# Rows for the scan's transposes: a ScalarE copy and split matmuls, or DMA copies and plain transposes

## The chip, the cores and the metric

The kernel runs on one core of a Trainium2 chip. A core has TensorE (PE; matmuls, with weight loads listed as PEld), VectorE (DVE), ScalarE (ACT), GpSimd (POOL) and SyncE (SP), which here only issues DMAs. The engines run their own instruction streams and wait for one another through semaphores. The metric is the device time of one execution in microseconds (us). Runs of this kernel spread over about half a per cent.

## The reference

Two layers over `x` of 8 batches × 256 tokens × 128 features. Layer 0 adds a selective state-space block and a mixture of 8 experts to its input; layer 1 adds a retention block and a mixture of 16 experts. Only the state-space block of layer 0 is touched here. Cut to what matters:

```python
X_main = silu(conv(Xn @ W_up1.T) + conv_b)             # [b, l, 256]: here xm
pp     = X_main @ W_ll.T + b_ll
delta  = softplus(pp[..., :256])
Bm, Cm = pp[..., 256:272], pp[..., 272:]               # N = 16 states
A_bar  = exp(delta[..., None] * A)
U      = X_main[..., None] * (A_bar - 1) / A * Bm      # delta cancels
H      = A_bar * H + U                                 # a scan over the 256 tokens
Y      = (C * H).sum(states) * silu(Xn @ W_up2.T)
x      = x + Y @ W_down.T + b_down
```

## The kernel before

The work stands in one program with hand-written order for each engine; semaphores carry all dependencies. It has three parts: an opening (norms, convolution, projections, and a search for the top tokens of each expert), the **scan stage** over the 8 batches, and then the experts and layer 1.

**Opening.** PE runs `widen(j)` and `steps(j)` (L1349, L1380) for four chunks `j` of 512 tokens: matmuls of 512 columns for the convolution (L1364), the gate (L1368) and `delta` (L1394). Between them stand the counts of the search, `rank` (L1338): DVE prepares a comparison, PE counts it with a matmul of ones (L1106), DVE reads the count and prepares the next. There are 15 such counts, and after them counts of ties (L1113, L1116, L1118). ScalarE turns the chunks into `xm` and `gate` (L1845, L1848).

**Scan stage.** For a batch, `xm` of 256 tokens × 256 features (two halves `h` of 128 partitions) is needed with tokens on partitions, in three windows `q` of 2 × 44 tokens that overlap by one token. `STARTS = (0, 43, 85)` are their first tokens; the second piece of a window lies 128 tokens on. PE makes them in `turn(b, q)` (L1124): a matmul against the identity of 64 columns of `xcur` for each `h` and `j`. `xcur` (L112) is a copy of one batch of `xm` with a zero column ahead and behind. ScalarE makes it in `rows_now(b)` (L1749): once in the opening for batch 0, and at step 2 of batch b for batch b+1. `pro1a` turns windows 0 and 1, `pro1b` multiplies the batch by the B and C weights (L1154) and turns window 2, then signals `pro_x`. ScalarE takes the results out of PSUM in `pro_a` (L1759) and signals `pro_xe`; PE goes on with `pro2` (L1167), ScalarE with `btok` (`pro_b`, L1770).

The turned windows `xT` are the weights of `fill(b, par, u)` (L1203), which multiplies them by a band matrix made from B. Its eight results per batch feed two scan steps each on DVE (L571); a product with C on POOL (L2117) or, in a few steps, DVE (L525); and sums on PE (`y_pair`, L1213). PE works through `main(b)` (L1293) in this order: `fill` 2, `y_pair`, **`pro1a(b+1)`**, `fill` 3, `y_pair`, **`pro1b(b+1)`**, `fill` 4, `y_begin`, `y_pair`, `pro2(b+1)`, `fill` 5 and so on, down to `fill` 0 and 1 of the next batch and `pro3`. So the prologue of batch b+1 runs inside batch b. For batch 0 it runs in the opening: `pro1a(0)` and `pro1b(0)` stand in `widen(3)` after its first four convolution matmuls, `pro2(0)` after the next four.

**SP's queue** is one list in order. In the opening it loads weights, then, as soon as `blank` is zero, fills eight expert buffers of 1 MB (L931) and the image of the bands (L935, 17 DMAs) from SBUF into DRAM. After them comes `c_spread(b)` (L959) for each batch: it waits for `pro_xe`, writes C to DRAM (L966), passes B through DRAM into bands (`bands_through`, L949 and L957) and reads C back to all partitions (L977, two DMAs of 1 MB), which POOL's products wait for. A DMA's issue returns when it is queued; an engine's later instructions wait behind it until then.

Of the kernel before, what the change touches and what calls it, by code (L numbers as in the profile page):

```python
# [75 lines left out]
def layer_pair(nc, x, cf, mask_d, bits_i, bits_f, cols, conv_t, w_up1, w_up2, w_ll, a_log, a_log_t, w_down,  # L76
               wr0, w1_0, w2_0, b2_0, wq, wk, wv, wg, wo, wr1, br1, w1_1, w2_1, b_1, out):
    ctx = ExitStack()
    with ctx:
# [3 lines left out]
        def sem(name):  # L83
# [28 lines left out]
        xcur = sb("xcur", [P, NH2, XW])  # L112
# [13 lines left out]
        ekt = sb("ekt", [P, SLOTT * E1])  # L126
# [100 lines left out]
        xsT = sb("xsT", [P, 2, P])  # L227
# [45 lines left out]
                 "bw_done bd_in0 bd_in1 xcur_ready rest_ready sp_ps sp_free pro_x pro_xe pro_bt pro_bte bd_ready ld_p brow_ps brow_sb bias_in dg_ready "  # L273
# [65 lines left out]
        def later(k, n):  # L339
            return not isinstance(k, int) or k >= n  # L340
# [549 lines left out]
        def _(sp):  # L890
# [67 lines left out]

            def c_spread(b):  # L959
# [12 lines left out]
                for k in range(2):  # L972
                    if b > 1:
                        sp.wait_ge(S["z_pool"], by_pool(b - 2, 8 * k + 7))
                        if by_dve(b - 2, 8 * k + 7):
                            sp.wait_ge(S["z_dve"], by_dve(b - 2, 8 * k + 7))
                    sp.dma_start(cbc[par][:, 2048 * k:2048 * (k + 1)], crows[par, 2048 * k:2048 * (k + 1)].partition_broadcast(P)  # L977
                                 ).then_inc(S[f"c_in{par}{k}"], 16)

            c_spread(0)  # L980
# [84 lines left out]
        def _(pe):  # L1065
# [58 lines left out]
            def turn(b, q):  # L1124

                for h in range(NH2):
                    o = M0[:, q * DI + h * P:q * DI + (h + 1) * P] if q < 2 else M1[:, h * P:(h + 1) * P]
                    for j in range(2):
                        at = STARTS[q] + P * j
                        m = pe.matmul(o[64 * j:64 * j + 64, :], xcur[:, h, at:at + 64], ident[:, :], start=True, stop=True,  # L1130
                                      skip_group_check=True)
                return m

            def pro1a(b):

                pe.wait_ge(S["xcur_ready"], b + 1)
# [7 lines left out]
            def pro1b(b):  # L1144
# [8 lines left out]
                for h in range(NH2):  # L1153
                    pe.matmul(M1[:, L:2 * L], wbc[:, h, :], xcur[:, h, 1:1 + L], start=(h == 0), stop=(h == NH2 - 1),  # L1154
                              skip_group_check=True)
# [528 lines left out]
        def _(act):  # L1684
# [64 lines left out]
            def rows_now(b):  # L1749

                if later(b, 1):
                    act.wait_ge(S["pro_x"], b)
                else:
                    act.wait_ge(S["psd_free"], 4 + 2)
                    act.wait_ge(S["pool_link"], 5)
                act.sem_inc(S["waits_past"], 1)
                nc.scalar.activation(xcur[:, :, 1:1 + L], xm[:, :, bass.ds(b * L, L)], ACT.Copy).then_inc(S["xcur_ready"], 1)

# [25 lines left out]
            def main(b, par, more):  # L1784
                for s in range(16):
# [19 lines left out]
                    if more:  # L1805
                        if s == 2:
                            rows_now(b + 1)
# [32 lines left out]
            for j in range(NC):  # L1840
# [18 lines left out]
                if j == 0:  # L1859
                    rows_now(0)  # L1860
# [176 lines left out]
        def _(pool):  # L2037
# [7 lines left out]
            link(nc.gpsimd.memset(xcur[:, :, :], 0.0))  # L2045
# [247 lines left out]
```

## Time and profile before

| what | value |
|---|---|
| median of 3 runs | 565.35 us (562.91, 565.35, 565.52) |
| the profiled execution | 563.26 us, of which its span 561.4 us |
| PE busy | 501.7 us, 89% of the span |
| DVE busy | 405.5 us, 72% |
| POOL busy | 366.9 us, 65% |
| ACT busy | 326.6 us, 58% |

The span is what the trace covers; about 1.9 us of the execution lie around it. Matmuls are pipelined: one that is listed with 273 ns of busy time may start 55 ns after the one before. What a group of matmuls costs on PE is therefore read from the start of the group to the start of the next group.

### The profile page before, as it was taken

What the parts mean: (1) busy time and instruction counts of PE and PEld (TensorE: products, weight loads), DVE (VectorE), ACT (ScalarE), POOL (GpSimd) and SP (SyncE); (2) the same over time, 40 slices, a digit from 0 to 9 for tenths busy, and PEclk for the clock granted to TensorE, in tenths of its full rate; (3) what the DMA queues carried; (4) which work ended last, traced back from release to release, by engine and by line L of the source; (5) the groups of instructions that cost most, each with busy time, mean ns of one, the idle gap of its engine ahead of it and who ended that gap; (6) DMA issues with size and microseconds to landing.
All of it is one profiled execution on the core that took longest, in us unless ns stands there. A gap on an engine that the chain in (4) does not pass through costs nothing.

```text
span 561.4 us, 14195 instructions
## 1 busy us (share of the span) xinstructions
PE 501.7 (89%) x4743; PEld 359.5 (64%) x4744; DVE 405.5 (72%) x1007; ACT 326.6 (58%) x794; POOL 366.9 (65%) x333
## 2 busy tenths in 40 slices
PE   2999987869999999999899999896799899999980
PEld 0733445546667676666566776453567899999970
DVE  6456649898989999999982345588676766666664
ACT  2687679757898988987234335056755444444420
POOL 3278685778799999999786777602667145455550
PEclk9999996879999999999999999997999899999995
DMA  7899923070642615527526546797111222222107
GB/s 222 141 181 346 295 90 90 8 289 5 218 137 94 229 20 219 148 100 245 170 58 178 175 151 204 214 369 259 44 47 55 53 52 57 61 60 54 50 10 224
DMA packets 70639, 78.93 MB, mean 141 GB/s; under 512 B 18225, under 2 KB 56232, under 8 KB 67642
## 3 DMA queue, kind: packets, MB, share of 16 engines
q1 hardware_dynamic: 63850, 65.28, 37.4%
q0 software_dynamic: 5392, 11.76, 8.5%
q10 hardware_dynamic: 1344, 1.18, 0.7%
q8 instruction: 33, 0.54, 0.4%
q14 instruction: 20, 0.16, 0.1%
HBM read 56.65 MB, written 22.59 MB: 141 GB/s over the span
## 4 chain that ended last, share of the span: by engine, by line
PE 72%; DVE 14%; DMA 4%; issue 4%; ACT 3%; POOL 1%; SPq 1%; DVEq 0%; POOLq 0%; ACTq 0%
PE banks L1203 10%; PE banks L1213 10%; PE banks L1667 9%; PE banks L1654 8%; PE banks L1430 5%; PE banks L1290 5%; PE banks L1364 3%; DVE arena L571 3%; PE banks L1130 2%; PE banks L1394 2%; PE banks L1450 2%; PE banks L1507 2%; PE banks L1154 1%; DVE hbuf L769 1%; PE banks L1188 1%
## 5 line engine op out<-in xcount | busy, mean ns | idle before, releaser
L2117 POOL TENSOR_TENSOR arena<-arena,bd 128x512 f32<-128x512 f32 x121 | 153.5, 1296 | 26.2 <-DVE arena L571 20.4
L571 DVE TENSOR_TENSOR_SCAN arena<-banks,arena 128x256 f32<-128x256 f32 x256 | 154.9, 668 | 10.0 <-PE banks L1203 9.9
L1791 ACT ACTIVATE arena<-delta,nega 128x256 f32<-128x256 f32 x256 | 109.8, 497 | 29.1 <-PE banks L1213 20.2
L2213 POOL DMA_INDIRECT pair_rows<-w1b,xnT x48 | 50.1, 1044 | 58.3 <-DVE w1b L858 51.2
L1667 PE MATMUL banks<-arena,hbuf 128*128 x384 | 54.7, 285 | 0.7 <-issue 0.2
L1654 PE MATMUL banks<-xsT,xm 128*128 128x128 f32 x384 | 51.1, 276 | 0.8 <-DVE acc L832 0.8
L1667 PEld LDWEIGHTS banks<-arena,hbuf 128*128 128x128 f32 x384 | 46.5, 191 | 3.5 <-issue 2.0
L1654 PEld LDWEIGHTS banks<-xsT,xm 128*128 128x128 f32 x384 | 46.6, 192 | 1.4 <-DVE acc L832 1.0
L1203 PE MATMUL banks<-xnT,xnw 44*128 44x172 f32 x384 | 39.8, 343 | 6.0 <-DVE arena L571 3.4
L2161 POOL DMA_INDIRECT expert_rows<-gate,zbuf x32 | 35.2, 1099 | 14.8 <-issue 8.8
L1879 ACT ACTIVATE hbuf<-banks,colv 128x512 f32<-128x512 f32 x32 | 22.0, 688 | 37.5 <-PE banks L1290 36.8
L840 DVE COPY xm<-bd 128x512 f32 x48 | 20.6, 429 | 31.0 <-issue 27.5
L1203 PE MATMUL banks<-hbuf,xnw 44*128 44x172 f32 x384 | 37.6, 329 | 4.1 <-DVE arena L571 4.1
L2022 ACT ACTIVATE xsT<-banks 128x128 f32<-128x128 f32 x48 | 13.2, 277 | 47.3 <-PE banks L1643 47.3
L1203 PEld LDWEIGHTS banks<-xnT,xnw 44*128 44x128 f32 x384 | 30.9, 201 | 14.7 <-DVE arena L571 5.5
L2205 POOL DMA_INDIRECT slots_in<-xnw,slot x32 | 31.3, 978 | 9.9 <-issue 8.8
L1203 PEld LDWEIGHTS banks<-hbuf,xnw 44*128 44x128 f32 x384 | 29.1, 190 | 12.9 <-issue 6.2
L2030 ACT ACTIVATE hbuf<-banks,b1s 128x128 f32<-128x128 f32 x96 | 30.1, 365 | 11.3 <-PE banks L1654 11.3
L1364 PE MATMUL banks<-z2p,w1b 128*128 128x512 f32 x64 | 34.4, 668 | 1.7 <-POOL w1b L2050 1.7
L1213 PE MATMUL banks<-arena,z2p 64*64 64x256 f32 x512 | 35.6, 396 | 0.0
L1213 PE MATMUL banks<-arena,dga 64*64 64x256 f32 x512 | 35.1, 389 | 0.0
L849 DVE TENSOR_SCALAR hbuf<-banks,b1s 128x128 f32<-128x128 f32 x96 | 29.0, 343 | 1.7 <-PE banks L1654 1.7
(313 smaller groups left out, 989.7 us busy)
## 6 DMA issues: line engine op xcount, KB each, us to landing
bd<-c_rows SPq DMA_DIRECT2D x16, 1024.0 KB, 9.1
expert_rows<-blank SPq DMA_DIRECT2D x8, 1024.0 KB, 9.1
xnT<-expert_rows SPq DMA_DIRECT2D x4, 1024.0 KB, 5.1
bd<-in_w SPq DMA_DIRECT2D x4, 1024.0 KB, 13.9
arena<-in_w SPq DMA_DIRECT2D x4, 1024.0 KB, 14.2
slots_in<-blank POOLq DMA_DIRECT2D x1, 3120.0 KB
xnT<-slots_in SPq DMA_DIRECT2D x48, 65.0 KB
xnw<-expert_rows SPq DMA_DIRECT2D x3, 1024.0 KB
```

Of the source, the lines that this page charges most:

```text
L571: m = V.tensor_tensor_scan(ring[:, s, r, :], dw_view(s)[:, 2 * (s % 2) + r, :], ring[:, s, r, :], 0.0, ALU.add, ALU.mult)
L1203: m = pe.matmul(bank[(2 if h == 0 else 0) + j][:, 4 * STARTS[q]:4 * (STARTS[q] + WIN)], xT[rows, par, q, h * P:(h + 1) * P], band_cols(par ...
L1213: m = pe.matmul(bank[4 + j][64 * h:64 * h + 64, 0:L], weights(h)[rows, :], moving(h)[rows, :], start=start, stop=stop, skip_group_check=True)
L1364: m = pe.matmul(bank[q][:, :], wconv[:, k, h * P:(h + 1) * P], z2p[:, 2 * j:2 * j + 2, k:k + L], start=(k == 0), stop=(k == K - 1))
L1654: m = pe.matmul(bank[2 * (u % 2) + c // 2][:, c % 2 * P:(c % 2 + 1) * P], w1s[:, u % 2, c * P:(c + 1) * P], xsT[:, u % 2, :], start=True, ...
L1667: m = pe.matmul(bank[6 + u % 2][:, 0:P], hT[:, u % 2, c * P:(c + 1) * P], w2r[:, bass.ds(e, 1), c, :], start=(c == 0), stop=(c == HC - 1))
L1791: m = nc.scalar.activation(ring[:, s, r, :], delta[:, half(s), bass.ds(b * L, L)], ACT.Exp, scale=negs[:, half(s), n:n + 1])
L2030: m = nc.scalar.activation(hT[:, u % 2, c * P:(c + 1) * P], bank[2 * (u % 2)][:, c * P:(c + 1) * P], ACT.Relu, bias=b1s[:, u % 2, c:c + 1])
L2117: nc.gpsimd.tensor_tensor(ring[:, s, :, :], ring[:, s, :, :], c_view(par, s), ALU.mult).then_inc(S["z_pool"], 1)
L2161: nc.gpsimd.indirect_dma_start(out=moe[e], out_offset=bass.IndirectOffsetOnAxis(ap=idx[:, 4 * e + q:4 * e + q + 1], axis=0), in_=ye[:, e % ...
L2205: nc.gpsimd.indirect_dma_start(out=xd, out_offset=bass.IndirectOffsetOnAxis(ap=slot[:, w, t:t + 1], axis=0), in_=xnw[:, t, :], in_offset=N ...
L2213: nc.gpsimd.indirect_dma_start(out=yd, out_offset=bass.IndirectOffsetOnAxis(ap=xs[:, u, P:P + 1].bitcast(I32), axis=0), in_=ys[:, u % 4, : ...
```

## The change

Before, ScalarE copies a batch into the padded `xcur` and PE turns each 64-column piece by itself. After, SP copies the six overlapping pieces of a batch straight from `xm` into `xw` (SBUF to SBUF, 44 tokens each in a slot of 64, two buffers), and PE turns two pieces together with one plain 128×128 transpose: six per batch. The product by the B and C weights reads `xm` itself. `windows(0)` and `windows(1)` are issued ahead of `c_spread(0)`, `windows(b+2)` at the end of `c_spread(b)`. `windows(b)` waits until all earlier pieces have landed. To make room, two tiles of layer 1 (`ekt`, `xsT`) move into `dga`, which is free by then; POOL's memset of `xcur` becomes one of `xw`.

```diff
@@ -109,7 +109,7 @@
-        xcur = sb("xcur", [P, NH2, XW])
+        xw = sb("xw", [P, 2, NH2, WN, 2, 64])
@@ -123,7 +123,7 @@
-        ekt = sb("ekt", [P, SLOTT * E1])
+        ekt = dga[:, 0:SLOTT * E1]
@@ -224,7 +224,7 @@
-        xsT = sb("xsT", [P, 2, P])
+        xsT = dga[:, SLOTT * E1:SLOTT * E1 + 2 * P].rearrange("p (a d) -> p a d", a=2)
@@ -956,6 +956,18 @@
+            def windows(b):
+
+                if b > 0:
+                    sp.wait_ge(S["xw_in"], b * 96)
+                of = xm[:, :, b * L:(b + 1) * L]
+                to = xw[:, b % 2, :, :, :, :]
+                for q in range(WN):
+                    for j in range(2):
+                        first = int(q + j == 0)
+                        at = STARTS[q] + P * j - 1
+                        sp.dma_start(to[:, :, q, j, first:WK], of[:, :, at + first:at + WK]).then_inc(S["xw_in"], 16)
+
             def c_spread(b):
...
                     sp.dma_start(cbc[par][:, 2048 * k:2048 * (k + 1)], crows[par, 2048 * k:2048 * (k + 1)].partition_broadcast(P)
                                  ).then_inc(S[f"c_in{par}{k}"], 16)
-
+                if b + 2 < NB:
+                    windows(b + 2)
+
+            sp.wait_ge(S["psd_free"], 4 + 2)
+            sp.wait_ge(S["pool_link"], 4)
+            for b in range(2):
+                windows(b)
             c_spread(0)
@@ -1125,15 +1143,12 @@
                 for h in range(NH2):
                     o = M0[:, q * DI + h * P:q * DI + (h + 1) * P] if q < 2 else M1[:, h * P:(h + 1) * P]
-                    for j in range(2):
-                        at = STARTS[q] + P * j
-                        m = pe.matmul(o[64 * j:64 * j + 64, :], xcur[:, h, at:at + 64], ident[:, :], start=True, stop=True,
-                                      skip_group_check=True)
+                    m = pe.transpose(o, xw[:, b % 2, h, q, :, :].rearrange("p j c -> p (j c)"), ident[:, :])
                 return m
             def pro1a(b):
-                pe.wait_ge(S["xcur_ready"], b + 1)
+                pe.wait_ge(S["xw_in"], (b + 1) * 96)
@@ -1151,7 +1166,7 @@
-                    pe.matmul(M1[:, L:2 * L], wbc[:, h, :], xcur[:, h, 1:1 + L], start=(h == 0), stop=(h == NH2 - 1),
+                    pe.matmul(M1[:, L:2 * L], wbc[:, h, :], xm[:, h, b * L:(b + 1) * L], start=(h == 0), stop=(h == NH2 - 1),
                               skip_group_check=True)
@@ -1746,16 +1761,6 @@
-            def rows_now(b):
-
-                if later(b, 1):
-                    act.wait_ge(S["pro_x"], b)
-                else:
-                    act.wait_ge(S["psd_free"], 4 + 2)
-                    act.wait_ge(S["pool_link"], 5)
-                act.sem_inc(S["waits_past"], 1)
-                nc.scalar.activation(xcur[:, :, 1:1 + L], xm[:, :, bass.ds(b * L, L)], ACT.Copy).then_inc(S["xcur_ready"], 1)
...
-                        if s == 2:
-                            rows_now(b + 1)
...
-                if j == 0:
-                    rows_now(0)
@@ -2042,7 +2043,7 @@
-            link(nc.gpsimd.memset(xcur[:, :, :], 0.0))
+            link(nc.gpsimd.memset(xw[:, :, :, :, :, :].rearrange("p a h q j c -> p (a h q j c)"), 0.0))
```

On SP, between the fills of the opening (`expert_rows`, `band_rows`) and the first `c_spread`, before the change:

```order
L931 DMA expert_rows<-blank 2048x1x128 x7
L935 DMA band_rows<-blank 128x128 x16
L935 DMA band_rows<-blank 128x112
L966 DMA c_rows<-ccur 16x256 [waits pro_xe]
L977 DMA bd<-c_rows 128x2048 [waits c_out]
L977 DMA bd<-c_rows 128x2048
```

And after it, at the same place (`xw<-xm` are the pieces, six DMAs per batch):

```order
L931 DMA expert_rows<-blank 2048x1x128 x7
L935 DMA band_rows<-blank 128x128 x16
L935 DMA band_rows<-blank 128x112
L969 DMA xw<-xm 128x2x43 [waits pool_link,psd_free]
L969 DMA xw<-xm 128x2x44 x5
L969 DMA xw<-xm 128x2x43 [waits xw_in]
L969 DMA xw<-xm 128x2x44 x5
L978 DMA c_rows<-ccur 16x256 [waits pro_xe]
L989 DMA bd<-c_rows 128x2048 [waits c_out]
L989 DMA bd<-c_rows 128x2048
L969 DMA xw<-xm 128x2x43 [waits xw_in]
L969 DMA xw<-xm 128x2x44 x5
```

The pieces of batches 0 and 1 stand behind the fills and ahead of the first C row; those of batch 2 behind the first C read.

On PE, the prologue of batch 0 inside the opening, before the change (L1364 is the convolution, L1106 a count of the search, L1154 the B and C product):

```order
L1364 MATMUL banks<-z2p,w1b 128x512 x3
L1130 MATMUL banks<-ident,xcur 64x128 [waits sp_free,xcur_ready,sum_ready,rows_x]
L1130 MATMUL banks<-ident,xcur 64x128 x7
L1154 MATMUL banks<-xcur,wbc 128x256 [waits pool_link,ld_p]
L1154 MATMUL banks<-xcur,wbc 128x256
L1130 MATMUL banks<-ident,xcur 64x128 x4
L1106 MATMUL banks<-bd,onesb 128x384 [waits cnt_in,psd_free]
L1364 MATMUL banks<-z2p,w1b 128x512 x3
```

And after it, where the lines have moved on by 15 to 18 (L1146 is the transpose, L1124 the count):

```order
L1379 MATMUL banks<-z2p,w1b 128x512 x3
L1146 MATMUL banks<-ident,xw 128x128 [waits sp_free,xw_in,sum_ready,rows_x]
L1146 MATMUL banks<-ident,xw 128x128 x3
L1169 MATMUL banks<-xm,wbc 128x256 [waits pool_link,ld_p]
L1169 MATMUL banks<-xm,wbc 128x256
L1146 MATMUL banks<-ident,xw 128x128 x2
L1124 MATMUL banks<-bd,onesb 128x384 [waits cnt_in,psd_free]
L1379 MATMUL banks<-z2p,w1b 128x512 x3
```

PE's order is the same; twelve pieces are now six transposes, and the first of them waits for `xw_in`, a count that SP's DMAs raise, in place of `xcur_ready`.

## Rows read from the trace of the kernel before

**Rows 1.** Head of the page: the span; and its chain by engine.

```profile
span 561.4 us, 14195 instructions
PE 72%; DVE 14%; DMA 4%; issue 4%; ACT 3%; POOL 1%; SPq 1%; DVEq 0%; POOLq 0%; ACTq 0%
```

**Rows 2.** Busy by stretch, one batch: length, engines (PE first), PEclk, DMA share, GB/s.

```profile
174.07:197.05 22.98, 22.98 (x319) 16.00 (x320) 21.38 (x39) 20.20 (x55) 22.45 (x20) 1.00 0.42 145
```

**Rows 3.** Timeline of PE in that batch: start, busy us, line, shapes, count.

```profile
174.00 1.09 PE L1130 MATMUL banks<-ident,xcur 128*64 128x128 f32 x16
175.03 1.15 PE L1203 MATMUL banks<-hbuf,xnw 44*128 44x172 f32 x12
...
178.19 0.66 PE L1130 MATMUL banks<-ident,xcur 128*64 128x128 f32 x8
178.78 1.15 PE L1203 MATMUL banks<-hbuf,xnw 44*128 44x172 f32 x12
```

**Rows 4.** Timeline of PE around plain 128×128 transposes elsewhere (L1269, L1071).

```profile
281.18 0.66 PE L1269 MATMUL banks<-ident,xm 128*128 128x128 f32 x4
281.77 1.09 PE L1213 MATMUL banks<-arena,z2p 64*64 64x256 f32 x16
...
371.07 0.60 PE L1071 MATMUL banks<-ident,xnw 128*128 128x128 f32 x4
371.51 1.88 PE L1450 MATMUL banks<-delta,ident 128*128 128x512 f32 x4
```

**Rows 5.** Timeline of DVE: places in the scan where it waited for PE.

```profile
104.26 1.27 DVE L571 TENSOR_TENSOR_SCAN arena<-banks,arena 128x256 f32<-128x256 f32 x2 [1.96 <-PE banks L1203]
...
180.04 1.27 DVE L571 TENSOR_TENSOR_SCAN arena<-banks,arena 128x256 f32<-128x256 f32 x2 [0.55 <-PE banks L1203]
```

**Rows 6.** Timeline of SP's queue in the opening: start, us until the issue returned.

```profile
31.59 29.38 SPq L931 DMA_DIRECT2D expert_rows<-blank  x8
61.01 10.75 SPq L935 DMA_DIRECT2D band_rows<-blank  x17
```

**Rows 7.** Line L935 alone: ns per issue (min/median/max); time to landing.

```profile
L935 SPq DMA_DIRECT2D band_rows<-blank x17: 431/432/3161, 61.0 to 71.3; - x17
DMA to landing us min/median/max: 1.6/1.7/5.4
```

**Rows 8.** Timeline of PE, end of the opening.

```profile
70.88 1.09 PE L1130 MATMUL banks<-ident,xcur 128*64 128x128 f32 x16
...
73.55 0.34 PE L1106 MATMUL banks<-bd,onesb 128*128 128x384 bf16 x1
...
79.12 0.54 PE L1167 MATMUL banks<-signs,bcur 16*64 16x32 f32 x12 [1.62 <-ACT xnw L1768]
...
81.42 0.22 PE L1113 MATMUL banks<-bd,onesb 128*128 128x128 bf16 x1
```

**Rows 9.** Timeline of ACT at the same place: the first step of `pro_a(0)`.

```profile
77.37 0.47 ACT L1765 ACTIVATE ccur<-banks,cbias 48x256 f32<-48x256 f32 x1
```

**Rows 10.** DVE's search, waiting for the count of ties.

```profile
81.67 0.29 DVE L464 TENSOR_REDUCE above<-banks 128x8 f32<-128x128 f32 x1 [2.73 <-PE banks L1113]
```

**Rows 11.** Timeline of PE behind idle stretches.

```profile
89.92 2.09 PE L1203 MATMUL banks<-xnT,xnw 44*128 44x172 f32 x12 [2.49 <-ACT delta L1832]
...
102.68 1.44 PE L1203 MATMUL banks<-xnT,xnw 44*128 44x172 f32 x12
...
120.05 2.09 PE L1203 MATMUL banks<-hbuf,xnw 44*128 44x172 f32 x12 [2.09 <-DVE arena L571]
122.07 1.91 PE L1213 MATMUL banks<-arena,z2p 64*64 64x256 f32 x16
123.92 1.15 PE L1203 MATMUL banks<-hbuf,xnw 44*128 44x172 f32 x12
```

**Rows 12.** A stretch of PE: length, busy, PEclk, DMA share, GB/s.

```profile
118.00:122.00 4.00, 1.95 (x12) 0.50 0.98 368
```

**Rows 13.** Busy by stretch around the second pair of Rows 4 (columns as Rows 2).

```profile
370.00:380.00 10.00, 10.00 (x50) 6.95 (x49) 8.11 (x42) 6.76 (x17) 0.00 (x0) 1.00 1.05 386
```

More of the change, by code:

```diff
@@ L272, in layer_pair @@
                  "ps_ready ps_free psd_ready psd_free ab_ready scanned dw_ready c_out c_in00 c_in01 c_in10 c_in11 z_pool z_dve y_done "
-                 "bw_done bd_in0 bd_in1 xcur_ready rest_ready sp_ps sp_free pro_x pro_xe pro_bt pro_bte bd_ready ld_p brow_ps brow_sb bias_in dg_ready "
+                 "bw_done bd_in0 bd_in1 xw_in rest_ready sp_ps sp_free pro_x pro_xe pro_bt pro_bte bd_ready ld_p brow_ps brow_sb bias_in dg_ready "
                  "cb_ready m_ready t1_ready yg_ready dn_ready dn_evac "
```

## The prediction

> **What bounds the kernel now.** I read the page's head and its chain of waits first: the span is 561.4 us, and 72% of the chain lies on PE [rows 1]. The busy times by stretch come next: one batch of the scan stage takes 22.98 us, and PE is busy in all of it at granted clock 1.00, while DVE has 21.38, POOL 22.45 and ACT 20.20 us [rows 2]. So in the scan stage time taken off PE is time gained, until DVE or POOL is reached, and time taken off ACT is worth nothing. The timelines of PE, ACT, DVE and SP at the end of the opening come last, since the change puts a DMA in front of PE there. PE works without a gap from 70.88 until it waits 1.62 us for ACT's `pro_a(0)`, which ends at 79.12 [rows 8]. Then come the counts of ties at 81.42, and DVE waits for just these (2.73 us) [rows 8, 10]. DVE's first scan follows from the ties, so what PE loses ahead of 81.42 moves everything behind it.
>
> **The scan stage: PE.** A batch has two groups of L1130. From start to start, they take 175.03 − 174.00 = 1.03 and 178.78 − 178.19 = 0.59 us, 1.62 together [rows 3]. The new form stands elsewhere in the trace: four plain transposes take 281.77 − 281.18 = 0.59 us between `y_pair` matmuls, which are 64 wide, and 371.51 − 371.07 = 0.44 us between full ones [rows 4]. `pro1a` stands between the 64-wide `y_pair` and the 44-row `fill`, so four take 0.59. The two in `pro1b` follow the full L1154 and precede a `fill`: half of 0.44, and the 0.15 by which the two rows differ, 0.37. Together 0.96, a gain of 0.66 us per batch; with 0.44 + 0.22 it would be 0.96, which is the upper end.
>
> DVE limits it: in a batch it waits 0.55 us for the `fill` behind `pro1b` [rows 5]. If that `fill` comes 0.66 earlier, DVE is late by 0.11, though it makes this up at its later waits. I take 0.6 for each of the six batches 1 to 6, 3.6 us; lower end 0.3 each, if DVE's lateness is passed on, 1.8. Inside batch 0 PE runs at the low clock: its second group is followed by the `fill` on which DVE waits 1.96 us at 104.26 [rows 5]. At twice the times above, the gain is 2 × 0.66 = 1.3; with losses in the switch, 1.1. **Gain of the scan stage: 4.7 us**, between 2.9 and 7.1 (6 × 0.96 + 1.3).
>
> The Trainium skill's page "TensorE: Matmul & The Clock Gate", section "Part 4: PE-mode transpose", speaks against this: transposes would not count as PE activity in the way matmuls do, so the clock would not engage for them. By it, more transposes could pull PE to the low clock. The rows around four transposes between matmuls show clock 1.00 for ten microseconds [rows 13]; the trace so far does not bear the rule out for groups this short.
>
> **The scan stage: the rest.** ACT's copy per batch goes; ACT is not late anywhere that PE waits, so it counts nothing. SP issues six more DMAs per batch, behind the reads of C and ahead of the next batch's C row; the DMA engines are busy 42% of a batch [rows 2], and the pieces are wanted a whole batch after they are issued. Nothing waits behind SP there: 0 us. If a piece delayed the bands, on which the next batch's `fill` depends, it would cost at most one issue and landing, 2.2 us per batch; I keep that for the range only. POOL's larger memset lies in the first microseconds, ahead of a wait for loads: 0.
>
> **The opening: the new wait.** SP issues eight fills of 1 MB and 17 of the band image first. Their issues return at 31.59 + 29.38 = 60.97 and 61.01 + 10.75 = 71.76 [rows 6]. Only then come the six pieces of batch 0. PE wants them at 70.88 [rows 8]. An issue takes 0.43 us, with its gap 0.48 (most of the 17; one took 3.16), and a landing 1.7 [rows 7]. No copy from SBUF to SBUF is in the trace. So the sixth piece is issued at 71.85 + 5 × 0.48 = 74.25 and lands, with 2.0 us for its 256 short runs, at 76.3. Bounds: 75.8 (landing 1.6) and 80.5 (issues of 0.65, landing 5.4, the longest of the row). **PE stands 5.4 us**, from 70.88 to 76.3.
>
> The Trainium skill's page "DMA: Bandwidth & Descriptors", section "Specifications", asks for at least 512 B per transfer for full rate; the pieces here are runs of 176 B. By it they land later than the 512 B runs of rows 7, and each microsecond later adds one to the sum.
>
> Not all of that is lost. PE had 81.42 − 70.88 = 10.54 us until the ties, 1.62 of them waiting for ACT, so 8.92 of work [rows 8]. Less 0.66 for the transposes, it is 8.26. ACT's `pro_a(0)` started at 77.37, not because of PE [rows 9]; now it waits for `pro_x` near 80, takes 1.75 and is done before PE has finished the convolution behind it. So the 1.62 us vanish, PE alone counts. Windows of batch 1 keep SP from the first C row until about 79.3, before `pro_xe` comes: 0.
>
> And **the clock**: after idle stretches of 2.49 and 2.09 us PE's next groups took 2.09 us where they take 1.15 at the high clock, and the granted clock is 0.50 around the second [rows 11, 12], which is 1.2 GHz of 2.4. A stand of 5.4 us will do the same. What it costs: behind the second, the two groups from 120.05 to 123.92 ran at the low level, 3.87 us for half as much work, a loss of 1.9. Behind the first it lasted past 102.68, 12.8 us, a loss of up to 6.4 [rows 11]. I take 2.2, nearer to the short case: what follows here is the dense convolution, not small tiles with waits.
>
> Ties then at 76.3 + 8.26 + 2.2 = 86.8 instead of 81.42: **the opening loses 5.4 us.** DVE's own search would be ready before (its count at 73.55 moves to about 80, and the ties followed 7.9 us later with a wait of 2.73 in it [rows 8, 10]). Bounds: 75.8 + 8.0 + 0 gives a loss of 2.4; 80.5 + 8.3 + 6.4 gives 13.8, both ends unlikely.
>
> **The sum.** 5.4 − 4.7 = +0.7 us on the profiled execution's 563.26 (span 561.4 and 1.9 around it): 564.0. The median of the runs shown is 565.35, 2.1 above the profiled one; the mean of all four is 564.3. Put between, the result is **565.0 us**, one above the sum. A difference of 0.5%, 2.8 us, is about what a measurement can tell; this forecast is within it.
>
> **Rivals**, on the same base of 564.3.
>
> *Slower: the low clock stays through the search.* Place: PE from 76.3 to the ties. For it: 12.8 us at the low level behind 2.49 us of idleness [rows 11]; against it: there PE had small tiles. Price 6.4 in place of 2.2, so +4.9: 569.2. It decides if the clock is still low when the second batch of convolution matmuls runs, about 6 us after PE's restart. A late landing of the pieces comes to the same side.
>
> *Slower: the scan stage keeps its pace.* DVE needs 21.38 of 22.98 us and POOL 22.45 [rows 2]; if either sets the pace, only batch 0's 1.1 and about 0.2 per batch remain, 2.3: +3.1, 567.4. Against it: DVE's waits are for PE.
>
> *Faster: the stand is cheap and the transposes full.* The clock comes back at once (loss 3.2) and each batch gains the 0.96: 3.2 − 7.1 = −3.9, 560.4. For it: the 0.44 us group of rows 4. Against it: 281.18 has the right neighbours, and the clock fell twice after shorter gaps.
>
> *The transposes cool the clock in the scan stage.* The skill's rule of Part 4 in this kernel: PE falls to the low level around `pro1a`, and the two groups of 3.87 us of rows 11 recur in six batches, 1.9 each, against 4.7 gained and 5.4 lost: +12, 576. The rows 13 are against it.
>
> **Chances.** Forecast 0.57 (its own range 562 to 567.2), low clock or late landing 0.19, scan stage at its pace 0.08, faster 0.13, cooled clock 0.03. Faster than 0.5%: 0.13, with a little of the forecast's edge for what falls short of it. Slower: 0.19, half of the 0.08, the 0.03, about 0.26. Within: 0.61. The range is 561.0 to 569.5; it leaves out the cooled clock, the extremes of landing and clock, and the best half of the faster case.
>
> **What would show it.** The wait on PE's first transposes of `xw`, about 5 us, until a DMA; PEclk 0.5 behind it; the ties near 87 and the first scan as much later; a batch of about 22.4 us in the middle of the scan stage, its groups of transposes 0.59 and 0.37 from start to start; no wait of any engine for pieces from batch 1 on. The prediction is wrong if PE does not stand at the first transposes, if the stand is over 7 us, or if the batches do not get shorter.

## The result, and the profile after

The changed kernel took 574.17 us (median of four runs, 569.2 to 576.18) against 565.43 us before: a ratio of 1.0215, 95% interval 1.0155 to 1.0275. Run again (r1, in the experiments) it took 571.46 against 563.44 us, 1.0148 (1.0056 to 1.024). It is slower, by some 8 to 9 us between these medians, and outside the range of 561.0 to 569.5. Medians, ratios and intervals leave out the executions in a second, slower state that some runs fall into, and the ratios are the measurement's own estimates, not quotients of the medians beside them. The kernel before spread wider than the half per cent named ahead: beside r1 it took 559.81 to 567.70 us. The profiled execution has a span of 573.5 us, 12.1 more than [rows 1].

The head of the page, and its chain by engine:

```profile
span 573.5 us, 13940 instructions
PE 60%; DVE 17%; SPq 8%; issue 5%; ACT 4%; DMA 4%; POOL 2%; DVEq 0%; POOLq 0%; ACTq 0%
```

SP's queue, 1% of the chain in [rows 1], now has 8%. The timeline of SP in the opening (start, us until the issues returned) shows why, and answers [rows 6]:

```profile
29.50 34.43 SPq L931 DMA_DIRECT2D expert_rows<-blank  x8
63.98 12.42 SPq L935 DMA_DIRECT2D band_rows<-blank  x17
76.52 9.24 SPq L969 DMA_DIRECT2D xw<-xm  x12
86.95 0.32 SPq L978 DMA_DIRECT2D c_rows<-ccur  x1
```

The pieces' own line gives ns per issue, who waited for them (us, times), and their time to landing:

```profile
L969 SPq DMA_DIRECT2D xw<-xm x48: 593/637/3198, 76.5 to 227.3; - x48
...
  PE banks L1146: 14.0, 1
...
DMA to landing us min/median/max: 1.9/6.5/9.2
```

PE at that place, answering [rows 8] (L1146 is the turn, L1182 stands where L1167 stood, L1131 counts the ties as L1113 did):

```profile
65.70 2.31 PE L1379 MATMUL banks<-z2p,w1b 128*128 128x512 f32 x5
81.97 1.08 PE L1146 MATMUL banks<-ident,xw 128*128 128x128 f32 x4 [13.96 <-DMA xw<-xm]
...
89.28 0.54 PE L1182 MATMUL banks<-signs,bcur 16*64 16x32 f32 x12
...
91.57 0.22 PE L1131 MATMUL banks<-bd,onesb 128*128 128x128 bf16 x1
```

PE arrives at 68.01 and stands 13.96 us; the ties come at 91.57 and not at 81.42. From the chain of waits, in order of time, the last link ahead of it:

```profile
75.97 0.43 SPq L935
...
76.52 0.63 SPq L969
...
79.19 0.62 SPq L969
79.85 1.98 DMA xw<-xm
```

In the scan stage the turns are as light as forecast. One batch's groups on PE, answering [rows 3]:

```profile
164.04 0.66 PE L1146 MATMUL banks<-ident,xw 128*128 128x128 f32 x4
164.62 1.15 PE L1218 MATMUL banks<-xnT,xnw 44*128 44x172 f32 x12
...
167.69 0.38 PE L1146 MATMUL banks<-ident,xw 128*128 128x128 f32 x2
168.00 1.15 PE L1218 MATMUL banks<-xnT,xnw 44*128 44x172 f32 x12
```

That is 0.58 and 0.31 us from start to start. But of the time off PE, little comes out. Two later batches by stretch (columns as in [rows 2]: length, PE, PEld, DVE, ACT, POOL, clock, DMA share, GB/s):

```profile
192.43:215.20 22.77, 22.24 (x306) 15.43 (x302) 22.29 (x40) 19.66 (x54) 22.26 (x20) 1.00 0.51 158
215.20:238.10 22.90, 22.24 (x306) 15.43 (x302) 22.42 (x40) 19.65 (x54) 22.39 (x20) 1.00 0.51 158
```

PE is down from 22.98 to 22.24 us, the batch only to 22.90. DVE has gained 1 us of work, by one instruction, the product L525 that DVE takes over from POOL once a batch (an elementwise product with C):

```profile
192.94 1.86 DVE L525 TENSOR_TENSOR arena<-arena,bd 128x512 f32<-128x512 f32 x1
215.71 2.00 DVE L525 TENSOR_TENSOR arena<-arena,bd 128x512 f32<-128x512 f32 x1
```

In the kernel before it took 0.67 us at 181.23, 204.20 and 227.18. And POOL works through the batch without one wait for another engine, from one L2088 to the next in 22.90 us:

```profile
196.89 0.66 POOL L2088 TENSOR_TENSOR cb<-ccur,bcur 48x256 f32<-48x256 f32 x1
197.49 3.73 POOL L2118 TENSOR_TENSOR arena<-arena,bd 128x512 f32<-128x512 f32 x3
201.38 0.98 POOL L2105 DMA_INDIRECT xm<-token_rows,zbuf  x1 [0.16 <-issue]
202.38 11.11 POOL L2118 TENSOR_TENSOR arena<-arena,bd 128x512 f32<-128x512 f32 x9
213.65 0.98 POOL L2105 DMA_INDIRECT xm<-token_rows,zbuf  x1 [0.16 <-issue]
214.64 2.50 POOL L2118 TENSOR_TENSOR arena<-arena,bd 128x512 f32<-128x512 f32 x2
217.30 1.25 POOL L2105 DMA_INDIRECT xm<-token_rows,zbuf  x1 [0.16 <-issue]
218.57 1.29 POOL L2118 TENSOR_TENSOR arena<-arena,bd 128x512 f32<-128x512 f32 x1
219.79 0.65 POOL L2088 TENSOR_TENSOR cb<-ccur,bcur 48x256 f32<-48x256 f32 x1
```

One measure runs through all that follows: the moments at which SP writes the C row of a batch (`c_rows<-ccur`, eight times). They cut a profile into the opening, batches 0 and 1, five batch lengths of the steady scan stage, and the rest. For every profile taken, in us:

| kernel profiled | C row 0 at | C row 0 to 2 | C row 2 to 7 | C row 7 to end |
|---|---|---|---|---|
| before | 79.10 | 56.26 | 114.19 | 311.9 |
| before, second | 79.67 | 61.99 | 114.06 | 313.2 |
| before, third | 77.45 | 60.39 | 114.01 | 312.4 |
| after | 86.95 | 61.61 | 112.42 | 312.5 |
| after, again (r1) | 83.91 | 57.09 | 112.17 | 315.2 |
| c, after with product later | 83.35 | 56.98 | 111.34 | 320.2 |
| a, pieces ahead of image | 80.12 | 59.50 | 112.53 | 315.0 |
| b, pieces amid fills | 77.08 | 60.88 | 112.46 | 315.6 |
| d, b with product later | 78.79 | 60.75 | 111.17 | 315.1 |
| l, b with two gathers later | 75.99 | 57.22 | 111.62 | 314.5 |
| k, b with old turns in batches 0, 1 | 77.36 | 59.33 | 112.86 | 314.8 |
| e, b with old turns | 76.09 | 59.65 | 114.01 | 313.0 |
| h, b, gathers after the scan | 76.42 | 57.04 | 110.38 | (gathers in it) |
| i, before, gathers after the scan | 78.74 | 62.00 | 114.00 | (gathers in it) |

The 12.1 us between the first two profiles are by this +7.85 in the opening, +5.35 in batches 0 and 1, −1.77 in the scan stage and +0.67 behind it. The C row is not yet the start of the scan: DVE's first scan follows the ties, and came at 99.72 us against 89.56. Up to it the loss is 10.16 us, and from it to C row 2 3.04.

### The profile page after: what moved, and what is told of

The parts are those of the page before. It is cut to its first block, busy times and chain, and to the rows that moved or that the text cites. A ratio compares the mean times of both kernels' runs of the same rounds, so it can differ in the third digit from the quotient of the medians.

```text
span 573.5 us, 13940 instructions
## 1 busy us (share of the span) xinstructions
PE 498.1 (87%) x4599; PEld 357.2 (62%) x4600; DVE 409.0 (71%) x1007; ACT 322.1 (56%) x786; POOL 365.5 (64%) x333
## 4 chain that ended last, share of the span: by engine, by line
PE 60%; DVE 17%; SPq 8%; issue 5%; ACT 4%; DMA 4%; POOL 2%; DVEq 0%; POOLq 0%; ACTq 0%
PE banks L1682 8%; PE banks L1218 8%; PE banks L1669 8%; PE banks L1228 7%; DVE arena L571 7%; PE banks L1445 5%; SPq L931 5%; PE banks L1305 5%; SPq L935 2%; PE banks L1465 2%; PE banks L1522 2%; PE banks L1203 2%; DMA z2p<-pair_rows 1%; DVE arena L525 1%; DVE hbuf L375 1%
## 5 line engine op out<-in xcount | busy, mean ns | idle before, releaser
L1669 PE MATMUL banks<-dga,xm 128*128 128x128 f32 x384 | 51.2, 276 | 0.6 <-DVE acc L832 0.6
L1669 PEld LDWEIGHTS banks<-dga,xm 128*128 128x128 f32 x384 | 46.6, 192 | 1.2 <-DVE acc L832 0.8
L1218 PE MATMUL banks<-hbuf,xnw 44*128 44x172 f32 x384 | 39.3, 340 | 5.7 <-DVE arena L571 5.7
L2162 POOL DMA_INDIRECT expert_rows<-gate,zbuf x32 | 33.8, 1056 | 16.4 <-issue 8.5
L1218 PEld LDWEIGHTS banks<-xnT,xnw 44*128 44x128 f32 x384 | 31.4, 203 | 15.6 <-DVE arena L571 7.3
L2023 ACT ACTIVATE dga<-banks 128x128 f32<-128x128 f32 x48 | 13.2, 278 | 47.9 <-PE banks L1658 47.9
L1218 PEld LDWEIGHTS banks<-hbuf,xnw 44*128 44x128 f32 x384 | 30.5, 198 | 14.7 <-DVE arena L571 7.3
L1228 PE MATMUL banks<-arena,z2p 64*64 64x256 f32 x512 | 37.5, 412 | 0.0
```

What stands on the lines that cost most here:

```text
L1218: m = pe.matmul(bank[(2 if h == 0 else 0) + j][:, 4 * STARTS[q]:4 * (STARTS[q] + WIN)], xT[rows, par, q, h * P:(h + 1) * P], band_cols(par ...
L1228: m = pe.matmul(bank[4 + j][64 * h:64 * h + 64, 0:L], weights(h)[rows, :], moving(h)[rows, :], start=start, stop=stop, skip_group_check=True)
L1669: m = pe.matmul(bank[2 * (u % 2) + c // 2][:, c % 2 * P:(c % 2 + 1) * P], w1s[:, u % 2, c * P:(c + 1) * P], xsT[:, u % 2, :], start=True, ...
L2162: nc.gpsimd.indirect_dma_start(out=moe[e], out_offset=bass.IndirectOffsetOnAxis(ap=idx[:, 4 * e + q:4 * e + q + 1], axis=0), in_=ye[:, e % ...
```

## The experiments

Two questions are put apart. For the opening, the theory was that the loss is the pieces' place in SP's queue, behind fills and image; the rival, that the copies or the lighter turns cost it wherever they stand. For the scan stage, the first theory was that DVE's product, now beside a POOL product, gives the gain back; when that fell, the second was that POOL itself is the bound, with the product as its rival. A third question came up with the 5.35 us of batches 0 and 1: the change, or chance.

**The change again.** r1 is the changed kernel with no edit, as the base for b, c and d.

> The changed kernel once more, as the base of this group. Theory 1 (SP's fills of 8 MB set when the pieces of batch 0 are issued, and that moment varies from run to run): the wait of PE's first transposes is again 5 to 14 us long, ends 5.5 to 6 us after the last band-image issue returns, and the end of those issues lies somewhere between 71 and 77 us; the time is 569 to 577 us. Rival (the first profile was an outlier): issues end at 71.8 as in the kernel before, the wait is about 7 us, and the time is near 567 us. The products on DVE in batches 3 to 6 take 1.9 us again if they collide with a product on POOL (theory 1), 0.67 us if that was chance.

Measured: 571.46 us, and a stand of 11.65 us (of PE, the timeline):

```profile
78.92 1.09 PE L1146 MATMUL banks<-ident,xw 128*128 128x128 f32 x4 [11.65 <-DMA xw<-xm]
```

C row 0 comes at 83.91, 3 us sooner than in the first profile, since the fills were done sooner: the seventeen issues of L935 ended at 73.36 and not at 76.40. The kernel c, with the same opening, ended them at 72.81 and stood 9.32 us. In the profiles with the old opening they ended at 71.76, 69.46, 68.81 and 68.64. So the end of SP's first work is no fixed point: it moves by some us from run to run. But part of it is the change's. The same stretch of the fills, before and after (columns as in [rows 2]):

```profile
58.00:62.00 4.00, 3.87 (x10) 1.31 (x8) 2.61 (x8) 1.94 (x3) 3.84 (x4) 1.00 1.15 348
```

```profile
58.00:62.00 4.00, 4.00 (x11) 1.36 (x9) 2.69 (x9) 1.88 (x3) 3.84 (x4) 1.00 0.96 285
```

The DMA engines move 347 or 348 GB/s there in all four profiles of the old kernel and its variant i, and 284 to 286 in all ten that have the change in any form. The seventeen issues take 10.75 or 10.76 us in the four, 12.42 to 12.48 in the three with the changed order. In the changed order no piece is on its way yet at that time, and e has the old turns, so neither the pieces nor the turns slow the fills. What does is not shown. All ten share one thing that could reach the fills: by the order and sizes of the tiles in the program, `blank`, which every fill reads, lies elsewhere in SBUF. No run tests whether that is why.

**Pieces amid the fills.** b takes the pieces of batch 0 up the queue, behind the fourth fill of 1 MB; those of batch 1 go behind the first read of C.

```diff
+                if e == 3:
+                    sp.wait_ge(S["psd_free"], 4 + 2)
+                    sp.wait_ge(S["pool_link"], 4)
+                    windows(0)
...
+                if b == 0:
+                    windows(1)
                 if b + 2 < NB:
                     windows(b + 2)
...
-            sp.wait_ge(S["psd_free"], 4 + 2)
-            sp.wait_ge(S["pool_link"], 4)
-            for b in range(2):
-                windows(b)
             c_spread(0)
```

> The six pieces of batch 0 are issued after the fourth of the eight fills, those of batch 1 after the first C read. Theory 1: no engine waits for a piece any more, ties at about 80 us less the 0.66 of the transposes, so 9 to 13 us less than the changed kernel in the same profile stage, 562 to 565 us in all, the same as the kernel before within 0.5%; the scan stage keeps its 22.8 us per batch. Rival (the copies themselves are slow, or hurt PE or DVE in the scan stage): PE still waits several us in the opening, or the batches are longer than 22.9 us, and the time stays above 567 us.

Measured: 564.39 us (ten runs), 1.0017 of before (0.9975 to 1.0059), and 7.1 us under r1 on the same chip. SP's queue and PE in b:

```profile
46.62 6.71 SPq L940 DMA_DIRECT2D xw<-xm  x6
53.37 9.94 SPq L943 DMA_DIRECT2D expert_rows<-blank  x4
63.35 12.29 SPq L951 DMA_DIRECT2D band_rows<-blank  x17
77.08 0.32 SPq L982 DMA_DIRECT2D c_rows<-ccur  x1
```

```profile
68.77 0.60 PE L1148 MATMUL banks<-ident,xw 128*128 128x128 f32 x4
...
77.10 0.54 PE L1184 MATMUL banks<-signs,bcur 16*64 16x32 f32 x12 [2.87 <-ACT xnw L1775]
```

No wait stands at the first turn, C row 0 is 6.83 us earlier than in r1, and the first scan, at 89.24 and not 97.68, 8.44. The same copies, the same transposes, the same slow fills (284 GB/s), and another place in one queue: what PE lost in the opening hangs on that place.

**Pieces behind the fills, ahead of the image.** a is the smaller move.

```diff
+            sp.wait_ge(S["psd_free"], 4 + 2)
+            sp.wait_ge(S["pool_link"], 4)
+            windows(0)
...
-            for b in range(2):
-                windows(b)
+            windows(1)
             c_spread(0)
```

> The pieces of batch 0 are issued behind the eight fills of line 931 and ahead of the seventeen of line 935, those of batch 1 behind the seventeen, ahead of c_spread(0). Theory 1, the loss is TensorE's stand for the first six pieces: with 12.4 us less ahead of them on SP they land at 67 to 71 us, the stand of 9 to 14 us shrinks to 0 to 3 us, and the median comes within 2 us of b's (563 to 567 us). Rival, the loss is the c row of batch 0, which SP reaches late (83 to 87 us in the three profiles of the changed order, 79 before, 76 to 79 with the pieces amid the fills): here SP comes to it behind the seventeen and six more pieces, at 82 to 85 us as with the changed order, so that the median stays at 569 to 573 us.

Measured: 567.59 us (four runs), 1.0100 of before (1.0032 to 1.0168). PE does not stand for the pieces; it starts the turn at 70.45 without a wait. But SP was busy with batch 1's pieces when the first C row was ready:

```profile
60.00 7.88 SPq L940 DMA_DIRECT2D xw<-xm  x6
67.92 8.20 SPq L950 DMA_DIRECT2D band_rows<-blank  x17
76.16 3.92 SPq L940 DMA_DIRECT2D xw<-xm  x6
80.12 0.60 SPq L981 DMA_DIRECT2D c_rows<-ccur  x1
```

It is written at 80.12, where PE's L1182 had started at 78.78. So both theories have a part: the stand is gone, and the C row waits some 1.3 us behind the pieces of batch 1. Its first scan comes at 90.92 all the same, 6.76 us before r1's. The interval is too wide to weigh the two by the total.

**The product one step later.** c and d put DVE's product one scan step later in all batches but the last, c in the changed kernel and d in b.

```diff
-                    if s - 1 in own_steps(b):
-                        mult(b, par, s - 1, last)
+                    if s - (1 if last else 2) in own_steps(b):
+                        mult(b, par, s - (1 if last else 2), last)
```

> The changed kernel with one edit: in batches 3 to 6 DVE makes its product of step 7 one scan step later. Theory 1 (DVE's product waits for a POOL product that runs at the same time, and this eats the gain of the transposes): the four products fall from 1.9 to 0.7 us, batches 3 to 6 from 22.85 to about 22.1 us, the whole 3 to 5 us faster than the changed kernel, the opening as long as there. Rival (PE, POOL or the DMAs hold the batches at 22.8): products shorter, batches unchanged, time unchanged within 1 us. Second rival: the later place collides too, products stay at 1.3 to 2 us.

> Both edits. Theory 1: the gains add: no wait in the opening and batches of about 22.1 us, 9 to 13 and 3 to 5 us under the changed kernel, so 558 to 562 us, 0.6 to 1.3% faster than the kernel before. Rival (the two effects overlap, for instance since POOL at 22.4 us per batch becomes the bound once nothing is late at the start): no better than the run with the pieces amid the fills alone, 562 to 565 us.

Measured: c 572.55 us (three runs; 1.0135 of before, 1.0033 to 1.0238), d 568.96 us (eight runs; 1.0096, 1.0042 to 1.0149). Neither beats its parent; d is 4.6 us above b. The theory that the product's place costs the gain falls by c's own profile:

```profile
185.88 0.83 DVE L525 TENSOR_TENSOR arena<-arena,bd 128x512 f32<-128x512 f32 x1
208.05 1.57 DVE L525 TENSOR_TENSOR arena<-arena,bd 128x512 f32<-128x512 f32 x1
230.45 2.07 DVE L525 TENSOR_TENSOR arena<-arena,bd 128x512 f32<-128x512 f32 x1
253.34 2.06 DVE L525 TENSOR_TENSOR arena<-arena,bd 128x512 f32<-128x512 f32 x1
```

The first product is short, and the length between C rows is 22.17 us there; then the products grow again, with 22.40 and 22.89 us beside them, so the second rival came true for three of four. c gained 1.1 us on the changed kernel in these lengths and no more. POOL's own cycle did not change: from one L2088 to the next it takes 22.92 and 22.89 us in c too, and again POOL waits for no other engine between them:

```profile
188.81 0.64 POOL L2088 TENSOR_TENSOR cb<-ccur,bcur 48x256 f32<-48x256 f32 x1
...
211.73 0.64 POOL L2088 TENSOR_TENSOR cb<-ccur,bcur 48x256 f32<-48x256 f32 x1
...
234.62 0.64 POOL L2088 TENSOR_TENSOR cb<-ccur,bcur 48x256 f32<-48x256 f32 x1
```

Behind the scan more was lost than had been won: from C row 7 to POOL's clearing of `gate` at the end of the experts' scatters c took 115.85 and d 113.93 us, b 111.70. Why is not shown. The next suspect for the pace of the scan stage is POOL.

**POOL relieved.** h takes POOL's twelve gathers of expert rows out of the scan stage of b and issues them behind its last product. i does the same to the kernel before.

```diff
-                at = {4: 0, 7: 1, 11: 2} if more else {}
+                at = {}
...
-                for k in range(12, 4 * AHEAD):
+                for k in range(0, 4 * AHEAD):
```

> As b_pieces_amid_fills, but GpSimd's twelve row gathers of the scan stage, three in each of four batches, come after its last product. Theory 2, GpSimd is what bounds batches 3 to 6 (fifteen products of 1.24 us, one of 0.63, three gathers of 1.0 to 1.25 with 0.16 each: 22.9 us without a pause): without the gathers it has 3.5 us to spare, so the batches fall to TensorE's own 22.2 us, and TensorE never waits for the eighth scan step. Rival, VectorE's one product is the cause, that runs while a GpSimd product runs and takes 1.9 us for 0.67: the batches stay at 22.8 to 22.9 us as long as the product takes that. In both the gathers, some 1.14 us each, end up to 13 us later behind the scan, so the total says nothing.

> The kernel before with GpSimd's twelve gathers moved behind its last product, as in h_gathers_after_scan. Theory 2 (with the old turns TensorE's 22.97 us bound the batches, GpSimd's 22.9 stood right beside it, and only the lighter turns made GpSimd the bound): batches 3 to 6 stay at 22.97 us, against 22.17 in h, so the whole gain of the new turns, 0.80 us a batch, shows only between these two kernels without gathers. Rival, GpSimd bound the batches before as well: they fall here below 22.9 us. The total says nothing, by the 11 to 13 us of gathers behind the scan.

Measured, by stretch, one batch of h and one of i (one run each, of 575.8 and 587.25 us, which hold the gathers behind the scan):

```profile
199.50:221.67 22.17, 22.17 (x306) 15.43 (x302) 21.20 (x40) 19.65 (x54) 19.57 (x16) 1.00 0.47 153
```

```profile
185.81:208.78 22.97, 22.97 (x324) 15.99 (x320) 21.36 (x39) 20.20 (x55) 19.58 (x16) 1.00 0.38 136
```

In h the last three steady batches take 22.17 us each, with PE busy throughout, and DVE's product is back at 0.67. In i the last four stay at 22.96 to 22.98. So the new turns take 0.80 us a batch off PE, and POOL, which needs 22.9 with three gathers, lets 0.07 to 0.21 of it through. Before the change PE's 22.97 stood just above POOL's 22.9. In h the long product goes together with the gathers, so h alone does not part the two theories. c does, with POOL's unbroken 22.9 us wherever the product stands: the product of 1.9 us is how the limit reaches PE, not the limit. While POOL is never idle, DVE's product mostly meets one of POOL's.

**Two gathers later.** l keeps ten of the twelve in the scan stage and puts two into the 3.1 us that POOL stood behind it.

```diff
-                at = {4: 0, 7: 1, 11: 2} if more else {}
+                at = {4: 0, 7: 1} if b in (NB - 4, NB - 2) else {4: 0, 7: 1, 11: 2} if more else {}
...
-                        k = (b - (NB - 5)) * 3 + at[s]
+                        k = (0, 3, 5, 8)[b - (NB - 5)] + at[s]
...
-                for k in range(12, 4 * AHEAD):
+                for k in range(10, 4 * AHEAD):
```

> As b_pieces_amid_fills, but two of GpSimd's twelve gathers, one each of batches 4 and 6, come after its last product, where it stood 3.1 us for VectorE in b. Theory 2 (GpSimd's 22.9 us of unbroken work bounds batches 3 to 6, at 1.14 to 1.4 us a gather): the batches with two gathers fall to about 22.2 us, so that the c row of batch 7 comes 111.0 to 111.8 us after that of batch 2 (112.46 in b), and the two gathers behind the scan cost less than 1 us; the median is 0.5 to 1.5 us under b's, near 563 us. Rival, what GpSimd saves in the scan stage it pays behind it (two gathers of 1.25 us each): the same 564.4 us, with the scan stage shorter and the stretch behind it longer by the same 1 to 2.5 us. Either lies near what the runs scatter by; the stretches in the profile decide.

Measured: the stretches do what theory 2 says:

```profile
199.77:222.66 22.89, 22.24 (x306) 15.43 (x302) 22.41 (x40) 19.65 (x54) 22.54 (x20) 1.00 0.50 158
222.66:244.83 22.17, 22.17 (x306) 15.43 (x302) 21.35 (x40) 19.65 (x54) 21.64 (x19) 1.00 0.44 151
```

With one gather less POOL's cycle from one L2090 to the next is 21.71 us (204.37 to 226.08), and the second batch falls to 22.17 us; C rows 2 to 7 take 111.62 us (112.46 in b), and the stretch from C row 7 to the clearing of `gate` is 110.17, not longer. The profiled span of 559.3 us is the shortest of all. Yet the median is 564.17 us (twelve runs) beside 560.13 of before in that group, 1.0060 (1.0024 to 1.0096): a little slower. So neither b nor l beats the kernel before, though their steady scan stage is shorter in the profiles (112.46 and 111.62 us against 114.0 to 114.2) and their first scan no later (89.24 and 88.80 against 87.92 to 91.83).

**Old turns on the new pieces.** e turns the pieces by the old pairs of matmuls of 64 columns, k does so in batches 0 and 1 only; both in b's order. They were to tell whether lighter turns keep the clock at 1.2 GHz for longer in batches 0 and 1.

```diff
-                    m = pe.transpose(o, xw[:, b % 2, h, q, :, :].rearrange("p j c -> p (j c)"), ident[:, :])
+                    for j in range(2):
+                        m = pe.matmul(o[64 * j:64 * j + 64, :], xw[:, b % 2, h, q, j, :], ident[:, :], start=True, stop=True,
+                                      skip_group_check=True)
```

> The pieces as in b_pieces_amid_fills, but turned by the old pairs of matmuls of 64 rows instead of the plain transposes. In the profiles of all four kernels with transposes so far, batches 0 and 1 together took 57.0 to 61.6 us between the c rows' writes (56.3 in the profile before), and the 1.2 GHz level lasted 14 to 22 us in batch 1 (some 7 before). Theory 1, TensorE's lighter transposes leave it less to do and the clock falls sooner and for longer there: with the old matmuls batch 0 + 1 goes back to 56 to 57.5 us, the batches of the scan stage to 22.97 us each, so the median is 1 to 3 us below b's (561.5 to 563.5 us). Rival, the low level is chance or comes of the pieces' transfers beside the first batches: batch 0 + 1 stays at 60 to 61 us, the scan stage loses its 1.8 us, and the median is 565.5 to 567 us.

> As e_split_turns, but the old pairs of matmuls only in batches 0 and 1, the plain transposes from batch 2 on. Theory 1 (lighter transposes let the clock fall in batches 0 and 1): batch 0 + 1 at 56 to 57.5 us, the scan stage as in b (22.1, 21.8, 22.8, 22.9, 22.9), so the median is 3 to 4.5 us under b's 564.4, at 560 to 561.5 us. Rival (chance or transfers): as b, 564 to 565 us.

Measured: e 565.92 us (three runs; 1.0127 of before, 1.0034 to 1.0220), where its rival put it, and k 560.71 us (three runs; 0.9954, 0.9884 to 1.0023), where theory 1 put it. Batches 0 and 1 take 59.65 and 59.33 us: neither 56 nor 61. The totals decide nothing. The scan stage does: with the old turns on the new pieces it is 114.01 us, the value of before, so the pieces and their 48 issues cost it nothing, and the 1.5 to 2 us of b, a and r1 are the transposes'.

**The kernel before, twice more.**

> The kernel before, unchanged, for a second profile. If the longer low level in batch 1 of the changed kernel is its own, batch 0 + 1 is 56 to 57 us here again, with 1.2 GHz for 6 to 9 us in batch 1; if it is chance, anything to 61 us. The issue of the eight fills and the seventeen of the band image end anywhere from 71 to 75 us, if their pace is what changes from run to run. Batches 2 to 6 at 22.3 and 22.97 us in either case.

> The kernel before once more, for a third profile: batch 0 + 1 took 56.26 and 61.99 us in the first two. If that scatter is chance, 56 to 62 us here too, and batches 2 to 6 within 0.3 us of 114.1 us. The stretch of sixteen row scatters after the scan stage (first to last of thirty-two) took 41.99 and 41.49 us before and 43.6 to 44.0 us in six of the changed kernels, 41.5 to 41.9 in three: chance too, if 43.6 to 44.0 turns up here; otherwise open.

Measured: 570.81 and 566.08 us, one run each. Batches 0 and 1 took 61.99 and 60.39 us, where the first profile had 56.26. All profiles of either kind lie between 56 and 62, and the changed order alone gave 61.61, 57.09 and 56.98 (after, r1, c). So the 5.35 us of batches 0 and 1 in the first comparison are scatter: the first profile of before happened to have the shortest. Counted from the first scan to C row 2, the profiles fall into two groups: 43.3 to 45.8 us (before, r1, c, l, h) and 48.6 to 49.9 (all others), so kernels of either kind stand in both. In m the thirty-two row scatters from the first to the last took 41.89 us, as in the other two of before (41.99 and 41.49) and in after, d, e and k (41.49 to 41.91); in r1, a, b, c, h and l they took 43.6 to 44.0. The instructions are the same; what differs is how long PE ran at 1.2 GHz about its start: sixteen matmuls took 3.66 us in b (L1533) and 2.02 in before (L1516). That is not the change alone, for i, with the old turns and no pieces, has it too: 43.61 us, and the sixteen matmuls

```profile
413.99 3.65 PE L1516 MATMUL banks<-gate,xm 128*128 128x128 f32 x16 [0.78 <-ACT delta L1957]
```

Whether the change brings it about more often (six of nine profiles with the new turns, one of five with the old) is not shown. Why b and l do not come out faster stays open.

## Why the prediction was wrong, by its own steps

- *Which bound, and that the stand would come.* The place was right: PE stood for the first six pieces, once, and no engine waited for pieces after batch 0. The prediction named a stand of over 7 us as what would refute it, and it was 13.96, 11.65 and 9.32 us in three profiles.
- *The step that failed first: the end of SP's issues, 71.76, and PE's arrival, 70.88, taken as given.* The sum for the landing was 76.3; it was 81.97. Of the 5.67 us between, 4.67 are the later start of the pieces, since the seventeen issues ended at 76.40: the fills began 2.09 us earlier than in [rows 6] but held SP for 34.43 us and not 29.38, and the seventeen for 12.42 and not 10.75. Then come 0.93 for five issues at 0.67 instead of 0.48, and less than 0.1 around the landing. The landing itself took 1.98, as assumed (2.0) and 0.28 above the median of [rows 7], so the short runs cost little. PE came 2.87 us earlier, which lengthened the stand and not the loss. The prediction took the end from one profile and as unchanged by the edit. Neither held. It moves by 3 us or more from run to run, behind 38 to 47 us of queued transfers (71.76 to 68.64 in the old order, 76.40, 73.36 and 72.81 in the new), and the change slowed the fills from 348 to 285 GB/s, by a cause that stays open. The bound of 80.5 varied the issues and the landing only.
- *What followed the stand* was right: 8.26 us of work and 2.2 for the clock, 10.46 to the ties; it took 9.60, 10.61 and 10.50. The clock did fall to 1.2 GHz in the stand and came back within the convolution (granted 0.50 from 74 to 84 us and 1.00 from 86 us in the first profile), so the rival of a low clock that stays did not occur.
- *The opening's loss*, forecast as 5.4 us by the ties, is 8.2 over three profiles with the change's opening (after, r1 and c: 89.99 on the mean) and four with the old one (81.83); by DVE's first scan it is 8.1 (98.14 and 90.05), and by the ties of the first pair of profiles 10.15. By C row 0 it is only 6.0 (84.74 and 78.74), but the scan does not start from there.
- *The step that failed next: the gain of the scan stage, 4.7 us.* The price per batch was nearly right: the turns went from 1.62 to 0.89 us, 0.73 against 0.66, and h and i differ by 0.80. The limit was not. I let DVE absorb 0.06 and wrote that POOL has 22.45 us of 22.98 in [rows 2]; the 0.53 left were three pauses of 0.16 between POOL's own instructions, which no lighter PE can use. The five steady lengths gained 1.77 us, of which 1.21 in the one length ahead of DVE's first product. Batch 0's 1.1 us are not shown: batches 0 and 1 scatter between 56 and 62. The rival of a scan stage that keeps its pace, given 0.08, came closest in kind. It had named POOL, and argued that DVE's waits are for PE. That was true, and said nothing of POOL, which waits for nobody when it is the bound.
- *The cooled clock* did not come: the granted clock is 1.00 in every steady batch shown. The rule that spoke for it, in the Trainium skill's "TensorE: Matmul & The Clock Gate", "Part 4: PE-mode transpose", is not borne out by these rows for groups of two and four. They do not test it further, as such groups fill 0.89 of some 22 us.
- *The clause that nothing waits behind SP's new issues.* It held in the scan stage (e) and in the changed kernel; a showed its price elsewhere, 1.3 us for the first C row.

With the measured 8.2 and 1.8 the sum would be +6.4 us. The two comparisons of medians have +8.7 and +8.0, with intervals from +3.2 to +15.6. The 2 us of the scatters' stretch may be part of the rest in r1 (43.93 us), not in the first profile (41.49); the rest stays open.

## What to carry to other kernels

Before you move work from an engine into a DMA, find the queue it will stand in and read when that queue is free; take that moment from more than one run, do not count on the edit to leave it where it was, and if it lies near the moment of need, put the DMA further ahead in the queue, as b did. Before you count time off the bounding engine, add up the next engine's cycle with the pauses between its own instructions. An engine with 22.45 us of 22.98 is no spare half microsecond but the next bound. A profile of one execution can be 5 us lucky in a stage that the change does not touch: take a second profile of the same kernel before reading the difference.

## What was not expected of the hardware

A product of two SBUF operands on DVE takes 0.67 us while POOL gathers or stands, and up to 2.1 us when it starts beside a POOL product: the one at 192.94 took 1.86 us and ended 0.56 us after POOL's product had ended at 194.24. So it stood until then and ran after. In l the one at 223.17 began 0.27 us before POOL's product ended, and took 0.82. DVE's scans, with one operand in PSUM, keep their 0.66 us beside POOL. The Trainium skill states such a lock in "SBUF — State Buffer", section "SBUF: two separate sides": of a DVE instruction with two SBUF inputs and a GpSimd instruction that reads SBUF, the one that starts first keeps the shared ports to its end. The trace agrees, by the 0.67 and the 1.86.

Copies from SBUF to SBUF in runs of 176 B mostly cost SP 0.59 to 0.65 us an issue and land after 1.98 us when little else runs, 6.5 us in the median beside the rest. Once the first are under way, the issue of a fill of 1 MB holds SP for 2.9 us before the change and 2.9 to 3.6 after it, and a short copy queued behind the fills pays too: the first of the seventeen took 3.87 us, the others mostly 0.43.
